# Two attention layers and a mixture of experts: scores as 64-row matmuls on half of the array, and keys kept in one plane

## The chip, the cores and the metric
One core of one Trainium2 chip. The time is microseconds of the device for one launch of the whole program; a profiled execution gives the span of that core and the granted clock of its TensorE.

## The reference
Eight sequences of 512 tokens with 128 features. Layer 1 is attention without a mask, layer 2 is causal attention followed by four experts of which each token uses two. Both have 16 heads of 8 features. Cut to what matters:

```python
def attn(z):                                   # layer 1
    zn = (z - mean) / sqrt(var + 1e-5) * ln_scale + ln_bias
    q, k, v = heads(zn @ w_qkv)                # 16 heads of 8
    att = softmax(q @ k.T / 8 ** 0.5)          # 512 x 512 for each head
    return z + concat(att @ v) @ w_proj + b_proj

def ffn(x):                                    # layer 2
    h = rms(x) * n1_w
    q, k, v = rms(h @ wq.T) * qn_w, rms(h @ wk.T) * kn_w, h @ wv.T
    s = where(causal, q @ k.T * 8 ** -0.5, -inf)
    ao = concat(softmax(s) @ v) @ wo.T         # its first 32 columns set to 0
    x = x + ao
    xf = rms(x) * n2_w
    moe = sum(weight_e * expert_e(xf))         # top 2 of 4, first 32 columns set to 0
    return x + moe

x = x + attn(layernorm(x))
x = x + ffn(layernorm(x))
```

## The kernel before, in words
**Data.** To keep accuracy with bf16 matmuls, queries and keys are split into bf16 parts, and their products are laid out as 64 rows per head (48 rows of part products, 2 rows for the row maximum, the rest zero). `q_tok` and `k_tok` hold them by token; "rows" tasks transpose them, two heads (a pair) at a time, into 128 rows: rows 0 to 63 are the even head, rows 64 to 127 the odd one. `q_t` is [128, pair, 512]. `k_t` is [128, 2, pair, 512]: plane 0 has the even head's keys in rows 0 to 63 and zeros below, plane 1 the odd head's in rows 64 to 127 and zeros above (L399). So a 128-row matmul of a pair's queries with one plane gives one head's scores, the other head's rows meeting zeros. The zeros are written once, by two GpSimd memsets (L566).

**Tasks of attention**, for each layer and sequence:
- `rows` (L1046, four per layer: q 0, q 1, k 0, k 1): 16 transposes into a `wide` PSUM buffer (two buffers of two banks). VectorE copies queries to `q_t` whole (L834). Of keys it copies the lower 64 rows to plane 1 (L836), ScalarE the upper 64 to plane 0 (L681). VectorE's copy signals `wide_free`; ScalarE's signals `k_even`, for which the next filler of that buffer waits too (the dictionary `shared`, L993, L1008, L1064).
- `score` (L1065, 64 tiles of a head and 128 queries): one matmul of up to 512 keys into one of two `score` buffers of one bank, in layer 2 only the keys up to the diagonal, followed by a matmul with the identity that adds a 128-column mask (L1079). VectorE takes the negated row maximum (L846). Tile number n is head n // 4, query block n % 4. After 16 tiles (four heads) the maxima go into `q_tok`, and `max_rows` (L1081) transposes that group's queries again; ScalarE copies them to `q_t` (L687).
- `shifted` (L1093, 16 steps of four heads and 128 keys, in two halves of one pair): for the pair's two heads, one after the other, a matmul with keys as the stationary operand into the two banks of a `wide` buffer (L1103), and in layer 2 a mask matmul behind each (L1106). ScalarE takes the exponential (L697).
- `values` (L1108): four matmuls, each on 32 columns of the array (fp32, two passes), into `pv`.

**Order.** Five slots of tasks are written out by `slots` (L271), the third being a loop over six passes. A pass holds layer 2's attention of one sequence with the end of layer 1 and the preparation of the next sequence beside it, then layer 1's attention of the next with the experts and the preparation of layer 2 beside. `attention` (L154) interleaves scores, values, shifted halves and the tasks of `BESIDE2` and `BESIDE1` (L61, L92). Every engine walks the same list and does its part of each task, in order, so a task that waits on TensorE holds all behind it. All matmuls but the values and a 4-row and a 1-row setup matmul have 128 rows and 128 columns.

**Setup.** SyncE loads the weights. GpSimd writes identity and masks (L542 to L563, signal `consts`), then zeroes `q_tok`, `k_t`, `v_one` and `k_tok` (L564 to L571). TensorE transposes weights behind the loads. The first normalization of the first sequence has its statistics from VectorE (L760, L763), its reciprocal root from GpSimd (L577, L593) and its result from VectorE (L772).

## Time and profile before

| | |
|---|---|
| median of 3 runs | 1521.81 us (1520.47 to 1533.33) |
| span of the profiled execution | 1529.5 us; the page shows no time around it |
| granted TensorE clock, mean | 0.915 of full speed |
| TensorE, weight loads, VectorE, ScalarE, GpSimd busy | 80%, 40%, 66%, 52%, 12% |

PE is TensorE's matmuls, PEld its weight loads, DVE is VectorE, ACT ScalarE, POOL GpSimd. Matmuls are pipelined: the time that counts is from the start of one to the start of the next, and the duration shown is longer. PEclk is the granted share of full speed; at 0.5 the array runs at 1.2 GHz, at 1 at 2.4 GHz.

### The profile page before, as it was taken

What the parts mean: (1) busy time and instruction counts of PE and PEld (TensorE: products, weight loads), DVE (VectorE), ACT (ScalarE), POOL (GpSimd) and SP (SyncE); (2) the same over time, 40 slices, a digit from 0 to 9 for tenths busy, and PEclk for the clock granted to TensorE, in tenths of its full rate; (3) what the DMA queues carried; (4) which work ended last, traced back from release to release, by engine and by line L of the source; (5) the groups of instructions that cost most, each with busy time, mean ns of one, the idle gap of its engine ahead of it and who ended that gap; (6) DMA issues with size and microseconds to landing.
All of it is one profiled execution on the core that took longest, in us unless ns stands there. A gap on an engine that the chain in (4) does not pass through costs nothing.

```text
span 1529.5 us, 24767 instructions
## 1 busy us (share of the span) xinstructions
PE 1221.3 (80%) x8370; PEld 612.5 (40%) x8370; DVE 1005.2 (66%) x2361; ACT 790.5 (52%) x916; POOL 189.4 (12%) x239
## 2 busy tenths in 40 slices
PE   1795689888787897878977887878978789878877
PEld 1333234433443434524444344434335244454544
DVE  1675878786487847786567865877467875754522
ACT  1274275546454683647545574546736476453252
POOL 8103001210030100210012100301002010110000
PEclk8599799989998999989999899989999899978688
DMA  2000000000000000000000000000000000000000
GB/s 67 8 1 8 0 1 1 9 0 1 9 1 8 1 1 9 8 1 1 1 9 8 1 1 9 8 1 1 1 9 1 1 1 1 8 1 1 7 1 7
DMA packets 12652, 8.19 MB, mean 5 GB/s; under 512 B 1129, under 2 KB 12526, under 8 KB 12526
## 3 DMA queue, kind: packets, MB, share of 16 engines
q1 hardware_dynamic: 12526, 6.50, 1.5%
q8 instruction: 81, 1.33, 0.4%
q14 instruction: 45, 0.37, 0.1%
HBM read 4.40 MB, written 2.10 MB: 4 GB/s over the span
## 4 chain that ended last, share of the span: by engine, by line
PE 41%; DVE 23%; issue 19%; ACT 8%; DVEq 6%; POOL 3%; POOLq 0%; DMA 0%; ACTq 0%
DVE neg_max L846 10%; PE score L1076 9%; PE pv L1118 7%; PE wide L1157 7%; DVEq L745 6%; PE wide L1103 5%; PE score L1169 4%; ACT probs L697 3%; PE turn L984 2%; ACT k_t L681 2%; PE wide L1060 1%; DVE x L947 1%; PE score L1079 1%; ACT room L719 1%; DVE bn L760 1%
## 5 line engine op out<-in xcount | busy, mean ns | idle before, releaser
L846 DVE TENSOR_REDUCE neg_max<-score 128x1 f32<-128x512 f32 (+3 forms) x1024 | 562.6, 586 | 239.4 <-PE score L1079 162.8
L697 ACT ACTIVATE probs<-wide 128x1024 f32<-128x1024 f32 (+3 forms) x512 | 430.9, 863 | 372.2 <-PE wide L1103 197.1
L1076 PE MATMUL score<-k_t,q_t 128*128 128x512 bf16 (+3 forms) x1024 | 369.1, 377 | 173.6 <-DVE neg_max L846 119.7
L1076 PEld LDWEIGHTS score<-k_t,q_t 128*128 128x128 bf16 x1024 | 100.8, 100 | 502.0 <-DVE neg_max L846 348.6
L1103 PE MATMUL wide<-q_t,k_t 128*128 128x512 bf16 (+3 forms) x1024 | 283.4, 349 | 15.4 <-ACT probs L697 6.4
L1118 PE MATMUL pv<-probs,v_one 128*32 128x512 f32 (+3 forms) x2048 | 241.8, 545 | 1.0 <-ACT probs L697 0.8
L1103 PEld LDWEIGHTS wide<-q_t,k_t 128*128 128x128 bf16 x1024 | 97.0, 100 | 97.4 <-ACT probs L697 29.1
L687 ACT ACTIVATE q_t<-turn 128x1024 bf16<-128x1024 bf16 x64 | 65.4, 1022 | 95.7 <-PE turn L1090 95.6
L1079 PE MATMUL score<-mask_qk,id_b 128*128 128x128 bf16 x512 | 113.1, 226 | 0.0
L1106 PE MATMUL wide<-mask_kq,id_b 128*128 128x128 bf16 x512 | 105.1, 226 | 0.0
L1157 PE MATMUL wide<-att_t,wt 128*128 128x512 f32 x144 | 76.0, 669 | 12.0 <-ACT k_t L681 6.8
L577 POOL TENSOR_TENSOR ms<-mv,eps 128x4 f32<-128x4 f32 x24 | 4.8, 199 | 634.2 <-DVE mv L763 634.2
L719 ACT ACTIVATE room<-wide 128x1024 f32<-128x1024 f32 x48 | 49.1, 1023 | 58.4 <-PE wide L1157 57.9
L947 DVE SCALAR_TENSOR_TENSOR x<-score,wts,x 128x96 f32<-128x96 f32 x128 | 40.7, 318 | 53.7 <-PE score L1169 45.2
L1118 PEld LDWEIGHTS pv<-probs,v_one 128*32 128x32 f32 x2048 | 41.3, 110 | 70.1 <-issue 62.1
L1169 PE MATMUL score<-wt,room 128*128 128x96 f32 x512 | 65.9, 290 | 3.4 <-ACT room L719 1.8
L1169 PEld LDWEIGHTS score<-wt,room 128*128 128x128 f32 x512 | 63.7, 205 | 6.7 <-DVE neg_max L846 3.6
L681 ACT ACTIVATE k_t<-wide 64x2048 bf16<-64x2048 bf16 x32 | 59.5, 1867 | 11.8 <-PE wide L1060 11.8
L615 POOL TENSOR_TENSOR k_tok<-rest,part 128x512 bf16<-128x512 f32 x16 | 18.4, 1152 | 379.5 <-DVE part L821 379.5
L1157 PE MATMUL wide<-room,wt 128*128 128x512 f32 x128 | 58.3, 598 | 5.8 <-ACT probs L697 3.8
L703 ACT ACTIVATE o_t<-pv 128x512 f32<-128x512 f32 x64 | 38.2, 597 | 42.3 <-PE pv L1118 42.1
L1079 PEld LDWEIGHTS score<-mask_qk,id_b 128*128 128x128 bf16 x512 | 51.6, 101 | 9.3 <-issue 5.6
(156 smaller groups left out, 1408.5 us busy)
## 6 DMA issues: line engine op xcount, KB each, us to landing
x<-in_L_attn_z_dram SPq DMA_DIRECT2D x8, 256.0 KB, 2.9
out_dram<-x SPq DMA_DIRECT2D x8, 256.0 KB, 2.3
room<-in_L_ffn_e_l_dram SPq DMA_DIRECT2D x2, 256.0 KB
room<-in_L_ffn_e_up_dram SPq DMA_DIRECT2D x2, 128.0 KB
room<-in_L_ffn_e_w_dram SPq DMA_DIRECT2D x2, 128.0 KB
room<-in_L_ffn_e_l_dram SPq DMA_DIRECT2D x2, 128.0 KB
room<-in_L_ffn_e_down_dram SPq DMA_DIRECT2D x2, 128.0 KB
room<-in_L_attn_w_qkv_dram SPq DMA_DIRECT2D x1, 192.0 KB
```

The lines of the kernel that those rows point to most:

```text
L681: nc.scalar.activation(flat(k_t[layer][0:ROWS, 0, 4 * half:4 * half + 4, :]), flat(wide[buf][0:ROWS, :, :]).bitcast(BF16), ACT.Copy).then_ ...
L687: nc.scalar.activation(flat(q_t[layer][:, 2 * g:2 * g + 2, :]), turn[:, :].bitcast(BF16), ACT.Copy).then_inc(turn_free, 1)
L697: nc.scalar.activation(probs[:, i % RING, 2 * half:2 * half + 2, c0:], wide[buf][:, :, c0:], ACT.Exp).then_inc(wide_free[buf], 1)
L745: dve.drain()
L846: nc.vector.tensor_reduce(neg_max[:, layer, qb, h:h + 1], score[buf][:, 0:width], AX.X, ALU.max, negate=True).then_inc(score_free, 1)
L1076: ins = nc.tensor.matmul(score[buf][:, 0:width], q_t[layer][:, h // 2, P * qb:P * (qb + 1)], k_t[layer][:, h % 2, h // 2, 0:width], start= ...
L1079: ins = nc.tensor.matmul(score[buf][:, P * qb:width], id_b[:, :], mask_qk[:, :], start=False, stop=True)
L1103: ins = nc.tensor.matmul(wide[buf][:, k, c0:], k_t[layer][:, k, pair, P * kb:P * (kb + 1)], q_t[layer][:, pair, c0:], start=True, stop=not ...
L1106: ins = nc.tensor.matmul(wide[buf][:, k, c0:c0 + P], id_b[:, :], mask_kq[:, :], start=False, stop=True)
L1118: ins = nc.tensor.matmul(pv[32 * j:32 * j + 32, c0:], v_one[layer][:, kb, GROUP * g + j, :], probs[:, i % RING, j, c0:], start=(kb == 0), ...
L1157: ins = nc.tensor.matmul(wide[buf][:, a, :], wt[:, at + len(srcs) * a + k, :], moving, start=(k == 0), stop=(k == len(srcs) - 1))
L1169: ins = nc.tensor.matmul(score[buf][:, OUTC * e:OUTC * (e + 1)], hid[source][:, a, P * k:P * (k + 1)], wt[:, at + a, KEPT:], start=(a == 0 ...
```

## The change
`k_t` becomes [128, pair, 512], without planes and zeros, so its memsets go. VectorE copies all 128 rows of keys to it, as it does for queries; ScalarE's copy, the semaphores `k_even` and the dictionary `shared` go. Each score and shifted matmul has 64 rows: the head's own half of `q_t` and `k_t`, with a tile position in rows 0 or 64 of the array. Score tiles are taken in another order: in a pair, even and odd head by turns for each query block.

A mask is added by 64-row matmuls too. `id_half` holds two stationary operands of 64 rows in each half (the identity of the first and of the last 64 outputs). A masked score has two mask matmuls of 128 and 64 columns in place of one of 128. A masked half of `shifted` has first the two main matmuls, then two masks of 64 columns, then two of 128. GpSimd builds `id_half` and the masks in setup.

```diff
-        mask_f = spare[:, 0:2 * P].rearrange("p (a n) -> p a n", a=2)
+        tri_f = spare[:, 0:2 * P].rearrange("p (a b n) -> p a b n", a=2, b=2)
...
+        id_half = sb("id_half", [P, 2, P], BF16)
...
-        k_t = [sb(f"k_t{i}", [P, 2, PAIRS, TOKENS], BF16) for i in range(2)]
+        k_t = [sb(f"k_t{i}", [P, PAIRS, TOKENS], BF16) for i in range(2)]
...
+        def head_of(tile):
+
+            pair, at = divmod(tile, 2 * BLOCKS)
+            return 2 * pair + at % 2, at // 2
...
-            nc.gpsimd.affine_select(out=mask_f[:, 0, :], in_=mask_f[:, 0, :], compare_op=ALU.is_ge, fill=MASKED,
-                                    base=0, pattern=[[-1, P]], channel_multiplier=1)
-            nc.gpsimd.affine_select(out=mask_f[:, 1, :], in_=mask_f[:, 1, :], compare_op=ALU.is_ge, fill=MASKED,
-                                    base=0, pattern=[[1, P]], channel_multiplier=-1)
-
+            for a, sign in enumerate((-1, 1)):
+                for half in range(2):
+                    nc.gpsimd.affine_select(out=tri_f[:, a, half, :], in_=tri_f[:, a, half, :], compare_op=ALU.is_ge, fill=MASKED,
+                                            base=sign * ROWS * half, pattern=[[sign, ROWS]], channel_multiplier=-sign)
...
-            nc.gpsimd.tensor_copy(id_b[:, :], id_f[:, :])
-            nc.gpsimd.tensor_copy(mask_qk[:, :], mask_f[:, 0, :])
-            nc.gpsimd.tensor_copy(mask_kq[:, :], mask_f[:, 1, :]).then_inc(consts, 1)
+
+            nc.gpsimd.affine_select(out=tri_f[:, 0, 1, :], in_=tri_f[:, 0, 1, :], compare_op=ALU.is_ge, fill=0.0,
+                                    base=-ROWS, pattern=[[0, ROWS]], channel_multiplier=1)
+            nc.gpsimd.affine_select(out=tri_f[:, 1, 0, :], in_=tri_f[:, 1, 0, :], compare_op=ALU.is_ge, fill=0.0,
+                                    base=ROWS - 1, pattern=[[0, ROWS]], channel_multiplier=-1)
+            nc.gpsimd.memset(id_half[:, :, :], 0.0)
+            nc.gpsimd.memset(mask_qk[:, ROWS:], MASKED)
+            nc.gpsimd.memset(mask_kq[:, 0:ROWS], MASKED)
+            link(nc.gpsimd.tensor_copy(id_b[:, :], id_f[:, :]))
+            for half in range(2):
+                nc.gpsimd.tensor_tensor(id_half[:, half, ROWS * half:ROWS * (half + 1)], id_f[:, 0:ROWS], id_f[:, ROWS:], ALU.add)
+            nc.gpsimd.tensor_tensor(mask_qk[:, 0:ROWS], tri_f[:, 0, 0, :], tri_f[:, 0, 1, :], ALU.add)
+            nc.gpsimd.tensor_tensor(mask_kq[:, ROWS:], tri_f[:, 1, 0, :], tri_f[:, 1, 1, :], ALU.add).then_inc(consts, 1)
             for i in range(2):
                 nc.gpsimd.memset(q_tok[i][:, :, :, :], 0.0)
-                nc.gpsimd.memset(k_t[i][:, :, :, :], 0.0)
...
-                elif name == "rows":
-
-                    layer, what, half = args
-                    if what == "k":
-                        buf, full, _, _ = wide_of(now)
-                        act.wait_ge(wide_full, full)
-                        nc.scalar.activation(flat(k_t[layer][0:ROWS, 0, 4 * half:4 * half + 4, :]),
-                                             flat(wide[buf][0:ROWS, :, :]).bitcast(BF16), ACT.Copy).then_inc(k_even[layer], 1)
...
-                    if what == "q":
-                        ins = nc.vector.tensor_copy(flat(q_t[layer][:, 4 * half:4 * half + 4, :]), flat(wide[buf][:, :, :]).bitcast(BF16))
-                    else:
-                        ins = nc.vector.tensor_copy(flat(k_t[layer][ROWS:, 1, 4 * half:4 * half + 4, :]),
-                                                    flat(wide[buf][ROWS:, :, :]).bitcast(BF16))
-                    ins.then_inc(wide_free[buf], 1)
+                    dst = q_t[layer] if what == "q" else k_t[layer]
+                    nc.vector.tensor_copy(flat(dst[:, 4 * half:4 * half + 4, :]),
+                                          flat(wide[buf][:, :, :]).bitcast(BF16)).then_inc(wide_free[buf], 1)
...
-                    h, qb = divmod(tile, BLOCKS)
+                    h, qb = head_of(tile)
...
-                if fill and buf in shared:
-                    pe.wait_ge(*shared.pop(buf))
...
-                    ins = nc.tensor.matmul(score[buf][:, 0:width], q_t[layer][:, h // 2, P * qb:P * (qb + 1)],
-                                           k_t[layer][:, h % 2, h // 2, 0:width], start=True, stop=not layer)
+                    at = slice(ROWS * (h % 2), ROWS * (h % 2 + 1))
+                    where = (ROWS * (h % 2), 0)
+                    ins = nc.tensor.matmul(score[buf][:, 0:width], q_t[layer][at, h // 2, P * qb:P * (qb + 1)],
+                                           k_t[layer][at, h // 2, 0:width], start=True, stop=not layer, tile_position=where)
                     if layer:
-                        ins = nc.tensor.matmul(score[buf][:, P * qb:width], id_b[:, :], mask_qk[:, :], start=False, stop=True)
+                        nc.tensor.matmul(score[buf][:, P * qb:width], id_half[at, 0, :], mask_qk[at, :],
+                                         start=False, stop=False, tile_position=where)
+                        ins = nc.tensor.matmul(score[buf][:, P * qb + ROWS:width], id_half[at, 1, :], mask_qk[at, 0:ROWS],
+                                               start=False, stop=True, tile_position=where)
...
                     for k in range(2):
-                        ins = nc.tensor.matmul(wide[buf][:, k, c0:], k_t[layer][:, k, pair, P * kb:P * (kb + 1)],
-                                               q_t[layer][:, pair, c0:], start=True, stop=not layer)
-                        if layer:
-                            ins = nc.tensor.matmul(wide[buf][:, k, c0:c0 + P], id_b[:, :], mask_kq[:, :], start=False, stop=True)
+                        ins = nc.tensor.matmul(wide[buf][:, k, c0:], k_t[layer][ROWS * k:ROWS * (k + 1), pair, P * kb:P * (kb + 1)],
+                                         q_t[layer][ROWS * k:ROWS * (k + 1), pair, c0:], start=True, stop=not layer,
+                                         tile_position=(ROWS * k, 0))
+                    if layer:
+                        for k in range(2):
+                            at = slice(ROWS * k, ROWS * (k + 1))
+                            nc.tensor.matmul(wide[buf][:, k, c0:c0 + ROWS], id_half[at, 0, :], mask_kq[at, ROWS:],
+                                             start=False, stop=False, tile_position=(ROWS * k, 0))
+                        for k in range(2):
+                            at = slice(ROWS * k, ROWS * (k + 1))
+                            ins = nc.tensor.matmul(wide[buf][:, k, c0:c0 + P], id_half[at, 1, :], mask_kq[at, :],
+                                                   start=False, stop=True, tile_position=(ROWS * k, 0))
```

## Rows read from the trace of the kernel before
**Rows 1.** Page, part 1: engine, busy us, share of the span, instructions
```profile
PE 1221.3 (80%) x8370; PEld 612.5 (40%) x8370; DVE 1005.2 (66%) x2361; ACT 790.5 (52%) x916; POOL 189.4 (12%) x239
```
**Rows 2.** Page, part 4: the chain that ended last, by engine and line
```profile
PE 41%; DVE 23%; issue 19%; ACT 8%; DVEq 6%; POOL 3%; POOLq 0%; DMA 0%; ACTq 0%
DVE neg_max L846 10%; PE score L1076 9%; PE pv L1118 7%; PE wide L1157 7%; DVEq L745 6%; PE wide L1103 5%; PE score L1169 4%; ACT probs L697 3%; PE turn L984 2%; ACT k_t L681 2%; PE wide L1060 1%; DVE x L947 1%; PE score L1079 1%; ACT room L719 1%; DVE bn L760 1%
```
**Rows 3.** Groups by line and shape: count | busy us, mean ns | idle before
```profile
L1118 PE MATMUL pv<-probs,v_one 128*32 128x512 f32 x1280 | 174.6, 618 | 0.8 <-ACT probs L697 0.8
...
L681 ACT ACTIVATE k_t<-wide 64x2048 bf16<-64x2048 bf16 x32 | 59.5, 1867 | 11.8 <-PE wide L1060 11.8
...
L836 DVE COPY k_t<-wide 64x2048 bf16<-64x2048 bf16 x32 | 39.1, 1227 | 23.4 <-PE wide L1060 23.1
L834 DVE COPY q_t<-wide 128x2048 bf16<-128x2048 bf16 x32 | 38.7, 1212 | 14.0 <-PE wide L1060 14.0
...
L566 POOL MEMSET k_t<- 128x8192 bf16 x2 | 13.9, 6928 | 0.0
```
**Rows 4.** Timeline of the start: start us, us, engine, line, operation [idle before]
```profile
2.07 0.29 POOL L552 TENSOR_SCALAR_AFFINE_SELECT room<-room 128x128 f32<-128x128 f32 x1
...
24.10 0.38 DVE L763 BATCH_NORM_AGGREGATE mv<-bn 128x2 f32<-128x6 f32 x4
...
31.84 0.20 POOL L577 TENSOR_TENSOR ms<-mv,eps 128x4 f32<-128x4 f32 x1
...
33.24 1.11 DVE L772 TENSOR_SCALAR z<-x,mv,rstd 128x128 f32<-128x128 f32 x4 [8.76 <-POOL rstd L593]
...
56.16 3.63 ACT L681 ACTIVATE k_t<-wide 64x2048 bf16<-64x2048 bf16 x2 [5.39 <-PE wide L1060]
56.16 2.40 DVE L836 COPY k_t<-wide 64x2048 bf16<-64x2048 bf16 x2 [0.48 <-PE wide L1060]
```
**Rows 5.** Timeline of one pass, where expert matmuls refill the keys' buffers
```profile
710.10 1.23 DVE L836 COPY k_t<-wide 64x2048 bf16<-64x2048 bf16 x1 [1.28 <-PE wide L1060]
...
712.57 0.19 PEld L1157 LDWEIGHTS wide<-att_t,wt 128*128 128x128 f32 x1 [0.59 <-ACT k_t L681]
...
720.55 1.23 DVE L836 COPY k_t<-wide 64x2048 bf16<-64x2048 bf16 x1
...
722.74 0.19 PEld L1157 LDWEIGHTS wide<-att_t,wt 128*128 128x128 f32 x1 [1.63 <-ACT k_t L681]
```
**Rows 6.** Timeline, TensorE, an unmasked half: both matmuls merged, then the second alone
```profile
716.99 0.59 PE L1103 MATMUL wide<-q_t,k_t 128*128 128x512 bf16 x2
...
717.21 0.38 PE L1103 MATMUL wide<-q_t,k_t 128*128 128x512 bf16 x1
```
**Rows 7.** Timeline, TensorE, a masked half 512 wide, and the score behind it
```profile
780.67 0.38 PE L1103 MATMUL wide<-q_t,k_t 128*128 128x512 bf16 x1
780.89 0.22 PE L1106 MATMUL wide<-mask_kq,id_b 128*128 128x128 bf16 x1
780.95 0.38 PE L1103 MATMUL wide<-q_t,k_t 128*128 128x512 bf16 x1
...
781.22 0.23 PE L1076 MATMUL score<-k_t,q_t 128*128 128x128 bf16 x1
```
**Rows 8.** Timeline, TensorE, the score behind rows 6 and the values behind it
```profile
717.42 0.38 PE L1076 MATMUL score<-k_t,q_t 128*128 128x512 bf16 x1
717.73 1.07 PE L1118 MATMUL pv<-probs,v_one 128*32 128x512 f32 x8
```
**Rows 9.** Timeline, TensorE, setup: the last 128-row transpose, then one of 4 rows
```profile
21.23 0.27 PE L972 MATMUL wide<-id_f,room 128*128 128x128 f32 x1
21.43 0.22 PE L974 MATMUL turn<-id_f,room 4*128 4x4 f32 x1
```
**Rows 10.** Stretches: from:to us, busy us (instructions) of PE, PEld, DVE, ACT, POOL, then PEclk
```profile
642.90:822.60 179.70, 147.47 (x1043) 73.22 (x1043) 125.27 (x294) 99.88 (x115) 19.72 (x26) 0.94 0.02 4
...
1350.00:1529.00 179.00, 137.68 (x824) 81.32 (x820) 72.34 (x207) 64.30 (x83) 11.06 (x16) 0.80 0.01 4
```

## What the change should do to the time: a prediction
> **What bounds the kernel now.** I read the page's busy shares, its chain of waits, the groups by shape, the timeline at the places that the change touches, and the stretches with their clock. No engine is full: TensorE is busy 80% of the span, and that figure counts pipelined matmuls' overlaps [rows 1]. The chain that ended last alternates: 41% on TensorE, 23% on VectorE, 8% on ScalarE, 3% on GpSimd [rows 2]. Its largest pieces are a row maximum (L846, 10%) and the score matmul that feeds it (L1076, 9%): two score buffers go to and fro between TensorE and VectorE. So an edit to TensorE counts by about 41% of its size on average, an edit to ScalarE by far less unless it stands on the chain itself, as L681 does (2%, 27 us).
>
> The span is 1529.5 us; the page shows no separate time around it. That is 7.7 us above the median of the timed runs (1521.81) and inside them (1520.47 to 1533.33). I sum differences on the span and take them off the median. A measurement here tells about 1% (15 us) from no change.
>
> **Setup: -7.3 us.** Two memsets of the zero-padded `k_t` go, 13.9 us of GpSimd together [rows 3]. GpSimd is the late one there: VectorE ends the statistics that it needs at 24.48 (24.10 + 0.38), but GpSimd comes to them only at 31.84, after its memsets, and VectorE stands 8.76 us for it [rows 4]. What is added (four selects and two adds net, three small memsets, one more chained wait) I put at some 2.4 us, an estimate: six at the 0.29 of a 128-column select [rows 4] are 1.7, and 0.7 for the rest. GpSimd then arrives at 31.84 - 13.9 + 2.4 = 20.3, before 24.48, so the statistics are late next, and 31.84 - 24.5 = 7.3 us goes. The cover for the added 2.4 us is 4 us thick. Bounds: -6 to -9 (below, if the matmuls behind it meet a faster clock).
>
> **Key copies: -1.2 us at the start, -16 us later.** Before, VectorE copies 64 rows and ScalarE the other 64 at the same time; a 64-row copy costs VectorE 1.227 and ScalarE 1.867. VectorE's 128-row copy of queries takes 1.212, so it does all 128 rows of keys in the same 1.2 [rows 3]. It gains no work; ScalarE loses 59.5 us, 7.4 per sequence. At the start two copies end at 59.79 on ScalarE and at 58.56 on VectorE [rows 4]: -1.2. In the loop TensorE waits for ScalarE before it refills the buffer with expert matmuls: at 712.57 where VectorE had ended at 711.33 (1.24), at 722.74 where it had ended at 721.78 (0.96) [rows 5]. That is 2.2 us per sequence, 8 x 2.2 = 17.6 at most from these two places; I take 16, for another piece comes late soon after. ScalarE's own share of the chain, 27 us [rows 2], is the upper bound; 6 the lower, if the multiplication behind the experts waits for something else.
>
> **Shifted scores: -24 us.** Two matmuls of a half step, each with 128 rows of which 64 meet zeros, become two of 64 rows on separate halves of the array, into separate PSUM banks. Without mask they stand 0.21 us apart now (two end 0.59 after the first begins, one takes 0.38) [rows 6]. If they run beside each other, one spacing goes: 256 halves x 0.21 = 54. With mask, a 512-wide half goes matmul (780.67), mask (780.89), matmul (780.95), mask, and the score behind begins at 781.22, so 0.55 [rows 7]. At 128 columns each of the four costs the mask's 0.06, so 0.22; mean 0.385. After: a pair (0.21 or 0.06), a pair of 64-column masks (0.03) and a pair of 128-column masks (0.06): 0.30 or 0.15, mean 0.225. If the masks don't pair, or weight loads pace them, 0.06 more per pair and 0.03 for the short one: 0.375 at worst. So 0.16 to 0.01 saved; I take 0.13: 256 x 0.13 = 33. Together 87 us of TensorE. On the chain L1103 holds 5% = 76 us [rows 2] of some 177 that its matmuls stream (512 x 0.21 plain, 512 x 0.13 masked), so 43%: 37 us. When such a piece shrinks, VectorE's row maximum is late next, for the next score waits for its buffer; I let two thirds arrive: 24. Bounds 0 and 37.
>
> **Scores beside them: -4 us.** Score tiles now alternate halves of the array, so a score on the other half can run beside the first shifted matmul. That could save 0.2 on half of 512 places, but most scores wait for VectorE to free their buffer, not for the array. Bounds 0 and -20; I take 4.
>
> **The third matmul of a masked score: +12 us.** One 128-column mask becomes one of 128 and one of 64 columns, on the same half, so in sequence. A 128-column mask with its weight load costs 0.06 [rows 7]; the 64-column one 0.03 to 0.06, or 0.10 if its load is exposed. I take 0.045: 512 x 0.045 = 23. L1079 holds 1%, 15 us, of the chain [rows 2], half of its 512 x 0.06 = 31, so 12. Bounds 7 and 26.
>
> **Mode changes of the array: +17 us.** Before, score and shifted matmuls use the array as the transposes, experts and projections do; only the values (L1118, four column tiles) differ. Between a score and a shifted matmul of the same mode 0.21 passes, 717.21 to 717.42 [rows 6, 8]; between a score and the values 0.31, 717.42 to 717.73 [rows 8]: 0.10 for the change. The one place where the number of rows changes shows the same: the 4-row transpose begins 0.20 after the last 128-row one, 21.23 to 21.43 [rows 9], where a fp32 transpose of 128 columns streams in twice the 0.06 of a bf16 one. After the change every passage between 64-row scores and a 128-row transpose, expert or projection is such a change. In the written order the program has 505 changes before and 963 after (64 and 125 in a pass of the loop): 458 x 0.10 = 46 us. With the 36 to 41% that TensorE has of the chain, 17. Bounds 0 (a 64-row tile costs no drain) and 46.
>
> The Trainium skill (TensorEngine Tiling (Array Packing), Tiling Modes, Key Properties) says that changing the tiling mode, not just the tile, drains the engine. The trace shows it for column tiles and for the 4-row transpose, not for 64 rows. By the rule the sum has the 17 us; if only column tiling drained, it would be 17 lower.
>
> **Sum.** -7.3 - 1.2 - 16 - 24 - 4 + 12 + 17 = -23.5: 1521.8 - 23.5 = 1498 us, 1.5% faster. What is left of it is mostly setup and ScalarE's copies; on TensorE itself the change nearly pays back what it saves.
>
> **Rivals.**
> - *The halves don't overlap, or VectorE takes all of it.* The 28 us of shifted and score pairs fall away: 1498 + 28 = 1526. For it: the score loop waits on VectorE's row maximum at 9 to 10% of the chain on either side [rows 2]. Against: eight matmuls of the values, 0.62 each [rows 3], end in 1.07 [rows 8], so tiles on separate parts do run together, though by columns.
>
> The Trainium skill (TensorE: Matmul & The Clock Gate, Part 3: Packing small matmuls) gives 3.07 times for four row tiles side by side; no run here shows row tiles.
> - *Most of TensorE's saving is real and the drains hide in waits.* Shifted 37, scores beside 9, mode changes 5: -7.3 - 1.2 - 20 - 37 - 9 + 10 + 5 = -60: 1462. For it: both engines wait for each other, so drains fall into idle time. Against: most passages are back to back.
> - *The clock falls, and the kernel is slower.* Paired, half-empty matmuls leave TensorE idler, and the granted clock drops more often. In the loop it is 0.94, in the thin last stretch, where TensorE stands longer between its pieces, 0.80 [rows 10]; both are mixtures of 1.2 and 2.4 GHz. At 0.80 in the 1070 us of the loop's six passes 0.14 x 2 = 28% more of the time, 300 us, is at half speed; a stretch that falls grows by TensorE's 41%, so 300 x 0.41 / 1.41 = 87 us are lost. Against the gain of 23.5: 1521.8 - 23.5 + 87 = 1585. It decides from 23.5 x 1.41 / 0.41 = 81 us more of half clock, a loop clock of 0.90. Against: the loop holds 0.94 with long waits already in it.
>
> **Numbers.** Forecast (1480 to 1512) 0.45; no overlap or VectorE late (1512 to 1535) 0.27; real saving (1450 to 1480) 0.16; clock or drains win (above 1535) 0.12. The range 1460 to 1534 leaves out a third of the favourable case (0.06) and the slow case (0.12). Faster by over 1% is below 1506.6: the favourable case and most of the forecast, 0.16 + 0.40 = 0.56. Slower by over 1%, above 1537: 0.11. Within 1%: 0.33.
>
> **What would show it.** VectorE's first normalization (L772) begins near 26 instead of 33.24. ScalarE has no copy of keys and some 60 us less work; VectorE's key copies take 1.2 at 128 rows. The two shifted matmuls of a half begin within 0.05 of each other; if 0.21 apart, that step is wrong. A 128-row transpose behind a 64-row score begins some 0.10 later than its stream ends. A masked score's three matmuls take 0.045 more. The loop's clock stays above 0.92. The forecast is wrong if a pass of the loop, 179.7 us in the one shown [rows 10], doesn't get about 2 us shorter.

## The result, and the profile after
The changed kernel took 1532.13 us (median of 20 runs, 1528.36 to 1537.71), the kernel before on the same chip 1526.74 (20 runs). The ratio is 1.0047, 95% interval 1.0031 to 1.0063: some 7 us slower, where 23.5 us faster was forecast. The time is inside the range; the direction is the other one.

The profiled execution has a span of 1533.1 us at a granted clock of 0.858, before 1529.5 at 0.915. The page's busy shares and its chain, against [rows 1, 2]:

```profile
PE 1224.6 (80%) x9394; PEld 598.3 (39%) x9394; DVE 1009.6 (66%) x2361; ACT 737.0 (48%) x884; POOL 181.4 (12%) x246
...
PE 48%; DVE 23%; issue 16%; DVEq 6%; ACT 4%; POOL 1%; SPq 1%; POOLq 0%; DMA 0%; ACTq 0%
DVE neg_max L848 10%; PE score L1073 10%; PE pv L1126 9%; PE wide L1165 8%; DVEq L750 6%; PE score L1177 4%; PE wide L1103 3%; PE turn L986 3%; PE wide L1058 2%; ACT probs L702 2%; DVE n L780 2%; PE wide L1031 2%; DVE x L949 1%; DVE bn L765 1%; PE score L1147 1%
```

ScalarE is busy 53 us less (its key copies took 59.5 [rows 3]), and its share of the chain halves (8 to 4%). The shifted matmuls fall from 5 to 3%. But TensorE as a whole rises from 41 to 48%: the values (7 to 9%), the experts (L1157, now L1165, 7 to 8%) and the transposes (L984, now L986, 2 to 3%), which the change doesn't touch, hold more of the chain than before.

The start, after (timeline, as [rows 4]): VectorE stands 1.56 us for GpSimd's root in place of 8.76, and the first normalization begins at 25.80 instead of 33.24.

```profile
25.80 1.11 DVE L777 TENSOR_SCALAR z<-x,mv,rstd 128x128 f32<-128x128 f32 x4 [1.56 <-POOL rstd L606]
```

The keys' copy and the expert matmul behind it, after (timeline, as [rows 5]): VectorE's copy of 128 rows takes the same 1.22 us, and TensorE starts 0.04 behind its end.

```profile
726.89 1.22 DVE L839 COPY k_t<-wide 128x2048 bf16<-128x2048 bf16 x1
...
728.15 0.30 PEld L1165 LDWEIGHTS wide<-att_t,wt 128*128 128x128 f32 x2 [0.61 <-DVE k_t L839]
```

An unmasked half between two scores, then transposes, and another pair, after (timeline, TensorE, as [rows 6, 8]):

```profile
685.46 0.39 PE L1073 MATMUL score<-k_t,q_t 64*128 64x512 bf16 x1
685.55 0.50 PE L1103 MATMUL wide<-q_t,k_t 64*128 64x512 bf16 x2
685.78 0.38 PE L1073 MATMUL score<-k_t,q_t 64*128 64x512 bf16 x1
686.09 0.66 PE L986 MATMUL turn<-id_f,o_t 128*128 128x128 f32 x4
...
715.21 0.39 PE L1103 MATMUL wide<-q_t,k_t 64*128 64x512 bf16 x2
```

Read it by starts. At 715.21 both matmuls of a pair end 0.39 after the first begins, what one takes alone, where two took 0.59 [rows 6]: they run beside each other. At 685.55 the pair begins 0.09 behind a score, which is on one half. From 685.78 to the transpose at 686.09 are 0.31 for a stream of 0.21: 0.10 for the change from 64 to 128 rows.

The second of these places is the more frequent one. Of the 256 unmasked halves in the trace, the two matmuls of a pair begin within 0.05 of each other in 83 (of the 256 masked ones in 123; before, in none). In 157 of the other 173 the first begins less than 0.15 behind a score and runs beside that, and the second follows later. So the overlap is there, but in layer 1 it is mostly one of a score with the first of the pair, not of the pair.

What the forecast thought unlikely is in the stretches. The columns are as in [rows 10]; the stretches of one pass are layer 1's attention, the experts with the start of layer 2's attention, and the rest of layer 2's attention with the preparation of the next sequence. First the kernel before, then the changed one:

```profile
666.60:719.32 52.72, 44.57 (x271) 18.71 (x270) 40.04 (x79) 31.16 (x34) 6.91 (x8) 0.90 0.00 1
719.32:798.07 78.75, 65.58 (x436) 33.02 (x434) 46.39 (x133) 42.00 (x46) 3.68 (x7) 0.96 0.02 5
798.07:846.44 48.37, 37.47 (x336) 21.46 (x335) 38.67 (x84) 26.35 (x36) 9.13 (x11) 0.95 0.02 7
```
```profile
669.33:725.78 56.45, 48.96 (x280) 17.45 (x280) 40.59 (x79) 29.82 (x34) 6.91 (x8) 0.75 0.00 1
725.78:803.17 77.39, 64.32 (x509) 33.21 (x508) 45.99 (x133) 40.77 (x45) 3.68 (x7) 0.93 0.02 5
803.17:851.98 48.81, 38.07 (x393) 21.92 (x391) 39.40 (x83) 22.85 (x34) 9.81 (x11) 0.89 0.02 7
```

In layer 1's attention the clock falls from 0.90 to 0.75, and the stretch grows by 3.7 us though its matmuls overlap; the next stretch gains 1.4. Whole pass: 179.84 at 0.94, and 182.65 at 0.86, so 2.8 us longer where the prediction's sign was about 2 shorter. Over all six passes that stretch has 0.90 to 0.91 before and 0.75 to 0.82 after, and is 2.9 us longer on average. The array also changes its mode more often in it: 37 times in place of 20.

What a lower clock costs can be read from the timed runs, since each lists its clock. Half-speed time is 2 x (1 - clock) x time. Over 89 runs of the kernel before, within each chip, a run that is 1 us longer at half speed is 0.27 us longer (0.23 to 0.30). The means of the clock are 0.861 over the 20 runs after and 0.921 before: 2 x 0.139 x 1532 = 426 us and 2 x 0.079 x 1525 = 242. The 184 us more at half speed would be worth 184 x 0.27 = 50 us. This is an estimate from a relation between runs, not an edit: the runs of one kernel differ by some 40 us of half speed, far less than 184. Over the 103 runs of the twelve kernels here with 64-row matmuls the same fit gives 0.26, but over the 20 runs of the changed kernel alone 0.14 (0.05 to 0.23), which would make it 26 us. The experiments look for what moves the clock.

### The profile page after: what moved, and what is told of

Same layout as the page of the kernel before. It is cut to its first block, busy times and chain, and to the rows that moved or that the text cites. A ratio compares the mean times of both kernels' runs of the same rounds, so it can differ in the third digit from the quotient of the medians.

```text
span 1533.1 us, 26732 instructions
## 1 busy us (share of the span) xinstructions
PE 1224.6 (80%) x9394; PEld 598.3 (39%) x9394; DVE 1009.6 (66%) x2361; ACT 737.0 (48%) x884; POOL 181.4 (12%) x246
## 4 chain that ended last, share of the span: by engine, by line
PE 48%; DVE 23%; issue 16%; DVEq 6%; ACT 4%; POOL 1%; SPq 1%; POOLq 0%; DMA 0%; ACTq 0%
DVE neg_max L848 10%; PE score L1073 10%; PE pv L1126 9%; PE wide L1165 8%; DVEq L750 6%; PE score L1177 4%; PE wide L1103 3%; PE turn L986 3%; PE wide L1058 2%; ACT probs L702 2%; DVE n L780 2%; PE wide L1031 2%; DVE x L949 1%; DVE bn L765 1%; PE score L1147 1%
## 5 line engine op out<-in xcount | busy, mean ns | idle before, releaser
L1073 PE MATMUL score<-k_t,q_t 64*128 64x512 bf16 (+3 forms) x1024 | 368.5, 410 | 181.3 <-DVE neg_max L848 135.2
L1073 PEld LDWEIGHTS score<-k_t,q_t 64*128 64x128 bf16 x1024 | 88.5, 97 | 540.6 <-DVE neg_max L848 382.8
L1103 PE MATMUL wide<-q_t,k_t 64*128 64x512 bf16 (+3 forms) x1024 | 254.5, 386 | 17.5 <-ACT probs L702 8.7
L1126 PE MATMUL pv<-probs,v_one 128*32 128x512 f32 (+3 forms) x2048 | 265.7, 595 | 2.2 <-ACT probs L702 1.4
L1076 PE MATMUL score<-mask_qk,id_half 64*128 64x128 bf16 x512 | 105.1, 230 | 0.0
L1078 PE MATMUL score<-mask_qk,id_half 64*128 64x64 bf16 x512 | 91.8, 199 | 0.0
L1103 PEld LDWEIGHTS wide<-q_t,k_t 64*128 64x128 bf16 x1024 | 66.1, 98 | 61.4 <-ACT probs L702 29.2
L1113 PE MATMUL wide<-mask_kq,id_half 64*128 64x128 bf16 x512 | 82.0, 231 | 0.0
L1165 PE MATMUL wide<-att_t,wt 128*128 128x512 f32 x144 | 75.6, 666 | 6.4 <-ACT room L724 4.5
L1109 PE MATMUL wide<-mask_kq,id_half 64*128 64x64 bf16 x512 | 74.2, 202 | 0.0
L1165 PE MATMUL wide<-room,wt 128*128 128x512 f32 x128 | 58.3, 598 | 7.3 <-ACT probs L702 5.4
```

The source lines that it names most:

```text
L1073: ins = nc.tensor.matmul(score[buf][:, 0:width], q_t[layer][at, h // 2, P * qb:P * (qb + 1)], k_t[layer][at, h // 2, 0:width], start=True, ...
L1076: nc.tensor.matmul(score[buf][:, P * qb:width], id_half[at, 0, :], mask_qk[at, :], start=False, stop=False, tile_position=where)
L1078: ins = nc.tensor.matmul(score[buf][:, P * qb + ROWS:width], id_half[at, 1, :], mask_qk[at, 0:ROWS], start=False, stop=True, tile_position ...
L1103: ins = nc.tensor.matmul(wide[buf][:, k, c0:], k_t[layer][ROWS * k:ROWS * (k + 1), pair, P * kb:P * (kb + 1)], q_t[layer][ROWS * k:ROWS * ...
L1109: nc.tensor.matmul(wide[buf][:, k, c0:c0 + ROWS], id_half[at, 0, :], mask_kq[at, ROWS:], start=False, stop=False, tile_position=(ROWS * k, 0))
L1113: ins = nc.tensor.matmul(wide[buf][:, k, c0:c0 + P], id_half[at, 1, :], mask_kq[at, :], start=False, stop=True, tile_position=(ROWS * k, 0))
```

## The experiments
Ratios are to the kernel before, with their 95% interval; 0.1% is 1.5 us. Three suspects could have eaten the gains: the clock, the mode changes (passages) of the array, VectorE late.

**What the parts are worth.** In `setup_alone` (the kernel before) VectorE zeroes just the zero halves, in place of GpSimd's memsets:

```diff
-                nc.gpsimd.memset(k_t[i][:, :, :, :], 0.0)
...
+                nc.vector.memset(k_t[i][ROWS:, 0, :, :], 0.0)
+                nc.vector.memset(k_t[i][0:ROWS, 1, :, :], 0.0)
```


> The kernel before, with only the setup step: VectorE, idle there, writes the zero halves of the keys' planes, and GpSimd's two memsets go. If the setup term of the prediction is right and reaches the end: VectorE's first normalization begins near 26 us instead of 33.24 and the time falls by 7 us, a ratio of 0.995. If the start is made good by a later wait: 0.999 to 1.001. The mean granted clock stays at 0.91 to 0.92.

0.9931 [0.9911, 0.9952]: -10.5 us, the fastest kernel of this study. In its trace layer 1's attention of the loop's first pass begins at 304.94 instead of 311.79, 6.9 earlier, so the setup step reaches the end in full. The rest may be clock: 0.925 over its ten runs, 0.920 over those of the kernel before on that chip.

In `copies_back` (the changed kernel) ScalarE copies the upper 64 rows again, and TensorE waits for it:

```diff
+                        nc.scalar.activation(flat(k_t[layer][0:ROWS, 4 * half:4 * half + 4, :]),
+                                             flat(wide[buf][0:ROWS, :, :]).bitcast(BF16), ACT.Copy).then_inc(k_even[layer], 1)
...
+                if fill and buf in shared:
+                    pe.wait_ge(*shared.pop(buf))
```


> The changed kernel with ScalarE copying the upper 64 rows of the keys again, VectorE the lower, and TensorE waiting for both. If the term of 16 us is right: 16 us slower than the changed kernel, a ratio to before of 1.013 to 1.017. If another piece comes late as soon: 1.004 to 1.008.

1.0201 [1.0157, 1.0246] against 1.0047: VectorE's single copies are worth some 23.5 us. Its six runs spread from 1547.55 to 1569.38 with clocks of 0.865 to 0.839, so a part of that is clock: 33 us more at half speed than the changed kernel, about 9 us at 0.27.

`order_back` (the changed kernel) takes the score tiles in the old order, all four of a head on one half:

```diff
-            return 2 * pair + at % 2, at // 2
+            return divmod(tile, BLOCKS)
```


> The changed kernel with score tiles in the old order (four query blocks of a head, then the next head), so that neighbouring scores lie on the same half of the array. If alternating halves let scores run beside each other: 4 us or more slower than the changed kernel, 1.007 or more. If the order is of no matter: 1.003 to 1.006. If pairs of equal width cost VectorE waits: 1.002 or less.

1.0254 [1.0221, 1.0286] at 0.839: the alternating order is worth 31 us to a kernel with halves, of which 19 would be clock at 0.27 (72 us more at half speed over its six runs). `setup_order` puts it into `setup_alone`, in 128 rows:

> The kernel before with the zeroes of the key planes written by VectorE (alone 0.9931) and the changed kernel's alternating order of the score tiles, scores still in 128 rows. The old order cost the changed kernel 1.0%ish to 2% when put back. If alternation pays only because two halves run side by side: 0.991 to 0.996. If the order itself helps whoever waits for the scores: at most 0.985. If it hurts a 128-row kernel: above 0.998.

1.0028 [1.0006, 1.005], 15 us slower than `setup_alone`. So the order is no gain by itself, it is a loss in 128 rows; what it brings to a kernel with halves comes with scores that can run beside others. This also splits the whole step without a price for the clock: -10.5 us by the setup, +15 by the order, and from `setup_order` to the changed kernel +3 (1.0028 to 1.0047, not told from nothing) for 64-row matmuls, masks and single key copies together.

`no_third` (the changed kernel) drops the 64-column mask of a score:

```diff
-                        ins = nc.tensor.matmul(score[buf][:, P * qb + ROWS:width], id_half[at, 1, :], mask_qk[at, 0:ROWS],
-                                               start=False, stop=True, tile_position=where)
```


> The changed kernel with the 64-column mask matmul of the scores left out (the masks of the second half of each diagonal block's rows in layer 2 are not applied). My 12 us for the third matmul of a masked score: 0.997 against the kernel before. If it is hidden beside other matmuls: 1.003 to 1.006, as the changed kernel. If it also takes mode passages out of the path: 0.985 to 0.992.

1.0027 [1.0007, 1.0047], between the forecasts and with an interval that overlaps the changed kernel's: some 3 us, at most 8.5 by the ends of the intervals. Its clock is lower, too (0.854 against 0.861), which at 0.27 takes back some 6 us of what the third matmul costs.

**Which layer, and streaming or clock.** `layer1_full` is the changed kernel with layer 1 as before: planes, 128-row scores and shifted matmuls, ScalarE's key copy. Only the alternating order of the score tiles stays, in both layers. It has 969 passages in the written order, the changed kernel 963. `layer2_full` is its mirror, with 905.

```diff
+                    if layer == FULL:
+                        for k in range(2):
+                            ins = nc.tensor.matmul(wide[buf][:, k, c0:], k_t[layer][:, k, pair, P * kb:P * (kb + 1)],
+                                                   q_t[layer][:, pair, c0:], start=True, stop=not layer)
```


> The changed kernel with layer 1 as it was (128-row scores and shifted matmuls on two planes, both engines copying its keys), layer 2 as changed. Passages between modes are as many as after the change (969 against 963). Theory C, the clock: half-filled matmuls of the unmasked layer let the granted clock fall, and that eats the gain. Then the mean clock returns from 0.86 to 0.90 or more, the stretch from the normalized keys (L812) to the router's exponential (L715) is about 3 us shorter in each pass, and the ratio to before is 0.985 to 0.995. Theory M, mode changes: they eat the gain, and are as many; the ratio stays at 1.000 to 1.010.

> The mirror: layer 2 as it was, layer 1 as changed, 905 passages between modes. Theory C: the clock stays near 0.86 to 0.87, layer 1's stretch stays long, and only setup and what the masked layer loses or gains changes: a ratio of 1.000 to 1.010. Theory M: somewhat fewer passages, 58 x 0.10 at most, so 0.999 to 1.005. If the third mask matmul is what costs, this kernel is faster than the changed one by 10 us or more, 0.998 or less.

1.001 [0.9982, 1.0039] and 1.0187 [1.015, 1.0223]. The first is in the range of theory M, not of theory C, though it also pays for the alternating order in layer 1's 128 rows (15 us in `setup_order`, for both layers); the second is outside both. Layer 1's attention and the rest of layer 2's in `layer1_full`, then layer 1's attention in `layer2_full` (stretches, columns as above):

```profile
669.34:720.56 51.22, 42.49 (x265) 18.24 (x270) 39.95 (x79) 29.10 (x34) 6.92 (x8) 0.93 0.00 1
...
798.31:849.75 51.44, 40.38 (x385) 21.91 (x387) 39.40 (x83) 26.37 (x35) 9.81 (x11) 0.86 0.02 6
```
```profile
674.36:731.09 56.73, 48.30 (x273) 17.27 (x272) 40.48 (x79) 31.26 (x35) 6.92 (x8) 0.76 0.00 1
```

With layer 1 in 128 rows the clock of its stretch is back at 0.93 and the stretch is 5 us shorter than the changed kernel's. That much of theory C came out, but the passages are as many only in the whole program: in this stretch they are 20 again, where the changed kernel has 37. And the rest of layer 2's attention, in halves, has 0.86 where the kernel before has 0.95, and is 3 us longer in the pass shown, so layer 2's halves lower the clock of their own stretch.

Four kernels have the alternating order and no GpSimd memset of the keys, and differ in which layer has halves (with single key copies and the new masks): neither, 1.0028 (`setup_order`); layer 2, 1.001; layer 1, 1.0187; both, 1.0047. Layer 1's halves cost 24 us by themselves and 6 beside layer 2's; layer 2's bring 3 us by themselves (within the noise) and 21 beside layer 1's. So layer 1's halves are a loss either way, the smaller one barely outside the noise, and the layers' shares don't add up. Why they don't isn't shown.

Is it that less streams there? `one_left_out` (the kernel before) leaves out the second shifted matmul of layer 1, 54 us of streaming; `before_extra` issues it twice; `pair_twice` (the changed kernel) issues layer 1's pair twice, `half_twice` just the first of it:

```diff
-                    for k in range(2):
+                    for k in range(2 if layer else 1):
...
-                    for k in range(2):
+                    for k in (0, 1) if layer else (0, 1, 1):
...
-                    for k in range(2):
+                    for k in (0, 1) if layer else (0, 1, 0, 1):
...
-                    for k in range(2):
+                    for k in (0, 1) if layer else (0, 0, 1):
```


> The kernel before with the second of layer 1's two shifted matmuls left out (the odd heads' scores of that layer are then not computed anew): TensorE streams 256 x 0.21 = 54 us less, as with pairs, but in 128 rows and with no new passage between modes. Theory C1, fewer streamed columns let the clock fall: half speed in the stretch from the normalized keys to the router's exponential rises from 14 us per pass to 25 or more, and the time falls by less than 10 us. Theory C2, half-filled rows count for less: the clock stays (13 to 17 us per pass at half speed, mean 0.90 or more) and the time falls by 15 to 25 us, 0.984 to 0.990. If these matmuls are hidden behind VectorE in any case: the clock stays and the time falls by less than 6 us.

> The kernel before with the second shifted 128-row matmul of layer 1 issued twice: 54 us more of streaming, no other edit; the control of the doubled pair. The clock has no reason to move from 0.91 to 0.92. If streaming there is on the path for the share that the chain gives TensorE (41 to 48%): 1.014 to 1.017. If VectorE or ScalarE holds layer 1's attention instead: at most 1.005, and then the cheapness of the doubled pair says nothing about the clock.

> The changed kernel, with layer 1's pair of shifted matmuls issued twice, the second time over the same result: 256 x 0.21 = 54 us more streaming on TensorE, no mode change more. Theory C: the clock rises in layer 1's attention from its half speed, the mean from 0.86 to 0.89 or more, and the time does not rise or falls: a ratio of 0.995 to 1.005. Without an effect of the clock the added work costs 40% of 54, 22 us: 1.015 to 1.022. If VectorE is late in any case: 1.005 to 1.010 at an unchanged clock.

> The changed kernel with the first of the two shifted 64-row matmuls of layer 1 issued twice (54 us more of streaming in half of the array, beside nothing or beside a score). The kernel with the pair issued twice streams as long, fills both halves with it, and gave 1.0065 at a granted clock of 0.880. If half-filled matmuls are what lowers the clock in layer 1's attention: clock at or below 0.865 and 1.013 to 1.020. If only TensorE's busy time counts and not how many rows are filled: as the doubled pair, clock 0.88, 1.005 to 1.008.

0.9954 [0.994, 0.9969], 1.0147 [1.0125, 1.0168], 1.0065 [1.0042, 1.0088] and 1.0083 [1.0058, 1.0108]. Layer 1's attention in the four, in that order:

```profile
665.87:717.62 51.75, 41.47 (x251) 16.98 (x255) 39.91 (x79) 31.05 (x34) 6.90 (x8) 0.90 0.00 1
```
```profile
682.73:737.99 55.26, 47.94 (x288) 20.57 (x287) 40.56 (x79) 31.15 (x34) 6.90 (x8) 0.91 0.00 1
```
```profile
667.10:720.78 53.68, 46.74 (x315) 18.18 (x315) 40.22 (x79) 30.06 (x33) 6.92 (x8) 0.85 0.01 1
```
```profile
670.87:725.79 54.92, 48.18 (x297) 17.79 (x296) 40.55 (x79) 30.06 (x33) 6.91 (x8) 0.81 0.00 1
```

In 128 rows 54 us less or more of streaming leave the clock at 0.90 and 0.91, and cost lopsidedly: 54 more are +22 us, as forecast, 54 less only -7, less than either theory had. In 64 rows the same 54 us more raise the clock, in the pass shown by 0.10 where both halves are filled and by 0.06 where one is (over the six passes from 0.78 to 0.85 and 0.82), and cost 3 and 5 us, the first not told apart from nothing, the second barely, and not from each other. `pair_twice` has the cost that was expected if VectorE is late, but not the unchanged clock that went with it; for `half_twice` neither theory's numbers came out: the clock of 0.872 is between, the cost near the one that counts streaming alone. What is shown is that 64-row matmuls in layer 1's attention lower the clock there and that more of them raise it again; how much of that is the empty rows and how much the time without matmuls isn't told apart.

**What a passage costs.** `tiny_64rows` puts a one-column matmul of 64 rows between the 128-column transposes of each pass, 624 passages more; `tiny_128rows` is its control in 128 rows. `before_tiny64` and `before_tiny128` are the same edits in the kernel before, which has neither halves nor the lower clock.

```diff
+                    if k:
+                        nc.tensor.matmul(turn[:, P * k:P * k + 1], id_b[0:ROWS, :], id_b[0:ROWS, 0:1], start=True, stop=True, tile_position=(0, 0))
```


> The changed kernel with a 64-row matmul of one column put between the 128-row transposes of each group of four (three in each; the transposes write over its result): 104 groups x 3 x 2 = 624 passages between modes more, besides 312 tiny matmuls. Against its twin with 128 rows the difference is the passages alone. At 0.10 each and 41% on the path: 26 us, 0.017 of the time. All on the path: 62 us. Hidden: under 5 us.

> The twin: the same tiny matmuls with 128 rows, so no passage between modes. 312 of them at the 0.06 of a small matmul, 41% on the path: 8 us slower than the changed kernel, a ratio to before of 1.005 to 1.012.

> The kernel before with a one-column matmul of 64 rows between the two transposes of each pass that writes 128 columns: 624 more passages of the array between its modes, nearly nothing more streamed. If passages cost here what they cost in the changed kernel (0.119 us each against the control): 0.045 to 0.050 above the 128-row control. If only those that find TensorE busy cost: 0.015 to 0.030 above it. If passages alone lower the granted clock, it falls below 0.90 here; if half-filled scores are needed for that, it stays at 0.91 to 0.92.

> The control: the kernel before with the same one-column matmuls in 128 rows, no further passage of the array. In the changed kernel this control cost 1.0164 against 1.0047, so here 1.008 to 1.015, at a clock of 0.91 to 0.92.

1.0651 [1.0618, 1.0684] and 1.0164 [1.0123, 1.0206]; before, 1.0384 [1.0358, 1.041] and 1.0057 [1.0038, 1.0075]. Transposes in `before_tiny64`, then in `before_tiny128` (timeline, TensorE):

```profile
422.74 0.33 PE L986 MATMUL turn<-id_f,o_t 128*128 128x128 f32 x1
423.00 0.17 PE L985 MATMUL turn<-id_b 64*128 64x1 bf16 x1
423.10 0.33 PE L986 MATMUL turn<-id_f,o_t 128*128 128x128 f32 x1
```
```profile
407.27 0.31 PE L986 MATMUL turn<-id_f,o_t 128*128 128x128 f32 x1
...
407.44 0.31 PE L986 MATMUL turn<-id_f,o_t 128*128 128x128 f32 x1
```

From transpose to transpose 0.36 against 0.17: 0.19 for two passages, 0.095 each. Of this 0.0327 x 1523 / 624 = 0.080 arrives at the end in the kernel before, at an unmoved clock (0.924 and 0.928), and 0.0487 x 1524 / 624 = 0.119 in the changed one, where the mean clock falls by 0.010 more. The forecasts for the controls were off (1.0057 is below its range, 1.0164 above). Passages cost nearly their whole length there, and they don't by themselves lower the clock. Layer 1's attention in `before_tiny64` shows it too, with 44 passages on average in place of 20:

```profile
696.28:749.83 53.55, 46.39 (x283) 19.49 (x282) 40.17 (x79) 31.28 (x34) 6.92 (x8) 0.94 0.00 1
```

Its clock is 0.94 where the control has 0.93, and the stretch is longer than the control's 51.70. So the 17 passages that the changed kernel has more in that stretch don't explain the clock, but at 0.080 to 0.119 each they are 1.4 to 2.0 us of its growth.

Two attempts to have fewer of them: `values_first` (the changed kernel, 853 passages) takes a step's first scores behind the values, so that all scores stand together, with the same edit in the kernel before as its control, `values_first_before`; `beside_grouped` (808) takes the tasks of the other layer ahead of them.

```diff
-        order += scores(share[0])
...
-        order += scores(share[1]) + [("shifted", layer, i, 0)] + beside[2 * i] + scores(share[2])
+        order += scores(share[0]) + scores(share[1]) + [("shifted", layer, i, 0)] + beside[2 * i] + scores(share[2])
```


> The changed kernel with the values of each step ahead of the scores that stood before them, so that they follow the work beside the attention directly: 853 passages between modes in place of 963, the same instructions. Theory M, mode changes on the path at 0.10 to 0.12 each: 11 to 13 us less than the change with its old order, a ratio to before of 0.995 to 0.998, beyond what the same move does to the kernel before. If they were a minor part: the same step as in the kernel before, within 3 us.

> The control: the same move in the kernel before, where it leaves the passages at 504 against 505. Its step is what the order alone does: -5 to +10 us, for scores come later to VectorE in each step. The difference to its twin is the price of 110 passages.

> The changed kernel with, besides, the work of the first half of each step put directly ahead of the values: 808 passages in place of 963. Theory M alone: 15 to 18 us less than the changed kernel, 0.993 to 0.996 of before. Against it: this work now comes half a step earlier, so its inputs are waited for; then 1.000 or more.

1.0223 [1.02, 1.0245], control 1.0193 [1.0167, 1.0219], and 1.0665 [1.0627, 1.0702]. The first two miss their forecasts by far. Over the changed kernel `values_first` costs 0.0176, over the kernel before the control 0.0193: the 110 passages it saves are worth 0.0017, 2.6 us or 0.024 each, not to be told from nothing within these intervals. The clock moves beside it (to 0.851 from 0.861, in the control to 0.919 from 0.921). Grouping presumably moves work to where its inputs aren't ready; the page's chain of `beside_grouped` has TensorE at 26% and 51% issue. What the passages of the kernel's own order cost remains unmeasured.

## Why the prediction was wrong
By the steps, forecast and measured, in us. The last column is an estimate: what is left when the clock of the two kernels compared is priced at the 0.27 above.

| step | forecast | measured | without clock |
|---|---|---|---|
| Setup | -7.3 | -10.5 (`setup_alone`) | -6 |
| Key copies | -17.2 | -23.5 (`copies_back`) | -15 |
| Scores beside them | -4 | -31 (`order_back`) | -12 |
| Shifted scores | -24 | not by itself; 54 less in layer 1 gives -7 | |
| Third matmul | +12 | +3 (`no_third`) | +9 |
| Mode changes | +17 | 458 x 0.080 to 0.119 = +37 to +55 if all are as those at the transposes; 458 x 0.024 = +11 by `values_first`, not told from nothing | |
| Clock | none (a rival) | | +50 (26 by the changed kernel's own runs), from 184 us at half speed |

**Clock.** The direction was lost by the step that gave the clock to a rival of slight chance and put it at nothing in the sum. "The loop holds 0.94 with long waits already in it" was the argument against it, and it doesn't bear: it is the 64-row matmuls that lower the clock, in layer 1's attention from 0.91 to 0.78 on average over six passes, and the trace of before holds none. The rival's own terms were good. It decides from a loop clock of 0.90, and the pass after has 0.86; 0.41 / 1.41 = 0.29 us per us at half speed was its price, and the runs of the kernel before give 0.27. That the clock falls, and with which matmuls, the kernels show; how much of the way from -23.5 to +7 is its fall rests on the price, which is an estimate.

**Mode changes.** The 0.10 was right (0.095 to 0.10, both ways). "With the 36 to 41% that TensorE has of the chain" was not where it was tried: 0.080 of 0.095 arrived between transposes. An average share of the chain says little of a place where TensorE holds the chain. Whether the passages of the change itself stand at such places isn't shown: `values_first` leaves their price between nothing and about 0.08, and the forecast's 17 us inside that. The Trainium skill (TensorEngine Tiling (Array Packing), Tiling Modes) says that a change of the tiling mode drains the engine; the traces now show a loss of 0.095 to 0.10 at such a change for 64 rows too.

**Shifted scores** was right only in part of the places. It priced a pair at the time of one; by the prediction's own sign, a begin within 0.05, that holds for 83 of 256 unmasked halves and 123 of 256 masked ones. In most of the others a score ahead runs beside the first, which the prediction had under **Scores beside them** as a rare case. The share that arrives was too large: leaving out 54 us in layer 1 brought 7, where this step's share (0.43 x 2/3) gives 15. In that kernel VectorE's row maximum holds 11% of the chain in place of 10, which fits "VectorE's row maximum is late next", more often than I let it be. The same 54 us added cost 22.

**Scores beside them** lies beyond its bound of -20 as measured, and inside it without the clock. That "most scores wait for VectorE to free their buffer, not for the array" leaves out that a shifted matmul can begin beside a score that is already running. The prediction also counted the new order as free; in 128 rows it costs 15 us. **Key copies** and **Third matmul** come near their forecasts once the clock is taken out.

Without clock, setup, copies and third mask are -6 - 15 + 9 = -12; with +26 to +50 for the clock that is +14 to +38, and +7 was measured. So all overlap of halves and the passages together are about -7 to -31. How this splits between the two stays open, as it rests on pieces measured in different kernels, each with a few us of doubt. Two kernels that would help were not tried: single key copies with layer 1 in 128 rows (planes would need a second copy from VectorE), and `layer1_full` with layer 1's score tiles in the old order, as the alternating one costs in 128 rows.

## What to carry to other kernels
Ahead of packing small matmuls on parts of the array, ask what it does to the granted clock of that stretch and how many times the array changes its mode; together they can cost more than the streaming saved. Look at the layers, or stretches, one by one: here the halves of one layer cost time and those of the other didn't. Price TensorE's stalls where they stand, not by its average share of the chain, and expect time taken off a shared chain to bring less than the same time added costs (here 7 us against 22). The cheapest part of a change can be its best: here taking the memset of the keys from GpSimd, 0.9931 by itself with VectorE doing it.

## What was not expected of the hardware
The clock of a stretch fell from 0.90 to between 0.75 and 0.82 with matmuls of 64 rows in it, while 54 us less streaming in 128 rows left it at 0.90; 54 us more in 64 rows brought it back to 0.85 for nearly nothing (+3 us, where +22 are paid in 128 rows). A mode change between 64 and 128 rows takes 0.095 to 0.10 us, and 44 in place of 20 of them in that stretch left its clock where it was. One kernel's executions differ by their clock: 0.27 us for each us at half speed, over 89 runs of the kernel before.
